# A graph kernel's edge softmax with its masks made once and fewer passes, and its first stage with column statistics, normalisation on ScalarE and one eviction in two on VectorE

### What does this kernel compute?

```python
h = maximum(layernorm(x), 0)
x = x + L0(h)        # three layers: sum over edges, scale, @ W + b, layernorm, relu between
h = maximum(layernorm(x), 0)
x = x + L1(h)        # two transformer convolutions:
    # alpha = (q[dst] * (k[src] + e)).sum(-1) / sqrt(C)      4 heads
    # expa  = exp(alpha - segment_max(alpha, dst)[dst])
    # attn  = expa / (segment_sum(expa, dst)[dst] + 1e-16)
    # out   = segment_sum(attn * (v[src] + e), dst) + x @ Wskip + bskip
```

### What was edited?

First stage: VectorE takes seven column statistics per item in place of sum, centring and sum of squares, joins their halves to a variance, and forms a reciprocal and a shift. ScalarE scales, shifts and clips each column into X, and no longer squares. VectorE moves the three-column part of the second product out of PSUM, and ScalarE the four-column part. Ring slots come free at normalisation, and stores and evictions are one item later. Softmax: the masks are made in the first score stage and kept, the subtraction and exponential go head by head, the product with the end mask goes because the backward scan takes a maximum in place of a sum, and 1e-16 is added inside two other passes. The output ring for edge features in the stage sage 1 has three slots in place of four.

```diff
--- before.py
+++ after.py
@@ -655,15 +655,17 @@
         R = sb("R", [P, ring, J, P])
         L = sb("L", [P, LB, UW])
         X = sb("X", [P, NB, UW])
-        SQ = sb("SQ", [P, 2, UW])
         hT = sb("hT", [P, 2, UW])
         O = sb("O", [P, OB, J, W0COLS])
-        total = sb("total", [P, 2, J])
-        ve, sd, rs = sb("ve", [P, 2, J]), sb("sd", [P, 2, J]), sb("rs", [P, 2, J])
+        stats = sb("stats", [P, J, nc.vector.BN_STATS_DIM])
+        total, apart, both = sb("total", [P, 4, J]), sb("apart", [P, J]), sb("both", [P, J])
+        ve, sd, rs, shift = (sb(n, [P, 2, J]) for n in ("ve", "sd", "rs", "shift"))
         psA, psB = st.psA, st.psB
         block = ctx.enter_context(nc.Block())
         wide = lambda ap: ap.rearrange("p (j d) -> p j d", d=P)
-        per_row = lambda ap: ap.unsqueeze(2).broadcast_to([P, J, P])
+
+        def source(i):
+            return R[:, i // 2 % ring, :, :] if i % 2 == 0 else wide(L[:, i // 2 % LB, :])
 
...
@@ -689,13 +691,14 @@
         def _(sp):
             def load(i):
                 if i // 2 >= LB:
-                    sp.wait_ge(s["sum"], i - 2 * LB + 1)
+                    sp.wait_ge(s["nm"], i - 2 * LB + 1)
                 for to, frm in loads[i]:
                     sp.dma_start(to, frm).then_inc(ld[i // 2 % LB], 16)
 
             def store(i):
                 u = i // 2
-                sp.wait_ge(s["o"], 2 * i + 2)
+                sp.wait_ge(s["o"], i + 1)
+                sp.wait_ge(s["o3"], i + 1)
                 if i % 2:
...
@@ -728,37 +731,45 @@
         def _(dve):
             own = Chain(dve, s["step"])
 
-            def enter(i):
+            def statistics(i):
                 u = i // 2
                 if i % 2 == 0:
-                    sem, n = landed(u)
-                    dve.wait_ge(sem, n)
-                    src = R[:, u % ring, :, :]
+                    dve.wait_ge(*landed(u))
                 else:
                     dve.wait_ge(ld[u % LB], need[i])
-                    src = wide(L[:, u % LB, :])
-                own.link(nc.vector.tensor_reduce(total[:, i % 2, :], src, AX.X, ALU.add))
-                if i >= NB:
-                    dve.wait_ge(s["tp"], 2 * (i - NB) + 2)
-                nc.vector.scalar_tensor_tensor(wide(X[:, i % NB, :]), per_row(total[:, i % 2, :]), -1.0 / P, src,
-                                               ALU.mult, ALU.add).then_inc(s["sum"], 1)
-                if i % 2 == 0:
-                    dve.wait_ge(s["sum"], i + 1)
-                    dve.sem_inc(s["xe"], 1)
+                for j in range(J):
+                    own.mark(nc.vector.bn_stats(stats[:, j, :], source(i)[:, j, :]))
 
             def variance(i):
-                dve.wait_ge(s["sq"], i // 2 + 1)
+
+                me, qe, mo, qo = (stats[:, :, k] for k in (1, 2, 4, 5))
+                own.wait()
+                own.mark(nc.vector.tensor_tensor(apart[:, :], me, mo, ALU.subtract))
+                own.mark(nc.vector.tensor_tensor(total[:, i % 4, :], me, mo, ALU.add))
+                own.link(nc.vector.tensor_tensor(both[:, :], qe, qo, ALU.add))
+                own.link(nc.vector.scalar_tensor_tensor(apart[:, :], apart[:, :], P / 4.0, apart[:, :],
+                                                        ALU.mult, ALU.mult))
                 if i >= 2:
                     dve.wait_ge(s["sd"], i - 1)
-                own.link(nc.vector.tensor_reduce(ve[:, i % 2, :], wide(SQ[:, i % 2, :]), AX.X, ALU.add))
-                nc.vector.tensor_scalar(ve[:, i % 2, :], ve[:, i % 2, :], 1.0 / P, EPS, ALU.mult, ALU.add
-                                        ).then_inc(s["ve"], 1)
-
-            def normalise(i):
+                nc.vector.tensor_tensor(ve[:, i % 2, :], both[:, :], apart[:, :], ALU.add).then_inc(s["ve"], 1)
+
+            def inverse(i):
                 dve.wait_ge(s["sd"], i + 1)
+                if i >= 2:
+                    dve.wait_ge(s["nm"], i - 1)
                 own.link(nc.vector.reciprocal(rs[:, i % 2, :], sd[:, i % 2, :]))
-                nc.vector.tensor_tensor(wide(X[:, i % NB, :]), wide(X[:, i % NB, :]), per_row(rs[:, i % 2, :]),
-                                        ALU.mult).then_inc(s["nm"], 1)
+                nc.vector.scalar_tensor_tensor(shift[:, i % 2, :], total[:, i % 4, :], -0.5, rs[:, i % 2, :],
+                                               ALU.mult, ALU.mult).then_inc(s["rs"], 1)
+                dve.wait_ge(s["rs"], i + 1)
+
+            def last_products_out(i):
+
+                h, (lo, n) = 1, HALVES[1]
+                if i >= OB:
+                    dve.wait_ge(sto[i % OB], 16 * (i // OB))
+                dve.wait_ge(s["y"], 2 * i + h + 1)
+                nc.vector.tensor_copy(O[:, i % OB, lo:lo + n, 0:P], wide(psB[:, 2 * (i % 2) + h, 0:n * P])
+                                      ).then_inc(s["o3"], 1)
 
             def node_aux(i):
...
@@ -769,68 +780,60 @@
 
             dve.wait_ge(st.slots_in, 16)
             own.link(nc.vector.tensor_copy(st.aux[:, :, 1], st.slot_n[:, :]))
-            for k in range(items + 2):
+            for k in range(items + 5):
+                if 2 <= k < items + 2:
+                    inverse(k - 2)
                 if k < items:
-                    enter(k)
-                if 1 <= k <= items and k % 2:
-                    variance(k - 1)
-                if k >= 2:
-                    normalise(k - 2)
-                    if k % 2:
-                        node_aux(k - 2)
+                    statistics(k)
+                    variance(k)
+                if 2 <= k < items + 2 and k % 2:
+                    node_aux(k - 2)
+                if k >= 5:
+                    last_products_out(k - 5)
 
         @block.scalar
         def _(act):
-            def squares(i):
-                act.wait_ge(s["sum"], i + 1)
-                if i % 2:
-                    if i >= 2:
-                        act.wait_ge(s["sd"], i - 1)
-                    for j in range(J):
-                        ins = act.activation(SQ[:, 1, j * P:(j + 1) * P], X[:, i % NB, j * P:(j + 1) * P], ACT.Square,
-                                             accum_out=ve[:, 1, j:j + 1])
-                    ins.then_inc(s["sq_n"], 1)
-                    return
+            def deviation(i):
+                act.wait_ge(s["ve"], i + 1)
                 if i >= 2:
-                    act.wait_ge(s["ve"], i // 2)
-                act.activation(SQ[:, 0, :], X[:, i % NB, :], ACT.Square).then_inc(s["sq"], 1)
-
-            def deviation(i):
-                if i >= 2:
-                    act.wait_ge(s["nm"], i - 1)
-                if i % 2:
-                    act.wait_ge(s["sq_n"], i // 2 + 1)
-                    act.activation(sd[:, 1, :], ve[:, 1, :], ACT.Sqrt, scale=1.0 / P, bias=st.eps[:, 0:1]
-                                   ).then_inc(s["sd"], 1)
-                    return
-                act.wait_ge(s["ve"], i // 2 + 1)
-                act.activation(sd[:, 0, :], ve[:, 0, :], ACT.Sqrt).then_inc(s["sd"], 1)
+                    act.wait_ge(s["rs"], i - 1)
+                act.activation(sd[:, i % 2, :], ve[:, i % 2, :], ACT.Sqrt, scale=1.0 / P, bias=st.eps[:, 0:1]
+                               ).then_inc(s["sd"], 1)
+
+            def normalise(i):
+                act.wait_ge(s["rs"], i + 1)
+                if i >= NB:
+                    act.wait_ge(s["tp"], 2 * (i - NB) + 2)
+                for j in range(J):
+                    ins = act.activation(X[:, i % NB, j * P:(j + 1) * P], source(i)[:, j, :], ACT.Relu,
+                                         scale=rs[:, i % 2, j:j + 1], bias=shift[:, i % 2, j:j + 1])
+                ins.then_inc(s["nm"], 1)
 
             def features(i):
                 for h, (lo, n) in enumerate(HALVES):
                     act.wait_ge(s["tp"], 2 * i + h + 1)
                     if i >= 2:
                         act.wait_ge(s["y"], 2 * (i - 2) + h + 1)
-                    act.activation(hT[:, i % 2, lo * P:(lo + n) * P], psA[:, 2 * (i % 2) + h, 0:n * P], ACT.Relu
+                    act.activation(hT[:, i % 2, lo * P:(lo + n) * P], psA[:, 2 * (i % 2) + h, 0:n * P], ACT.Copy
                                    ).then_inc(s["ht"], 1)
 
             def products_out(i):
                 if i >= OB:
                     act.wait_ge(sto[i % OB], 16 * (i // OB))
-                for h, (lo, n) in enumerate(HALVES):
-                    act.wait_ge(s["y"], 2 * i + h + 1)
-                    act.activation(O[:, i % OB, lo:lo + n, 0:P], wide(psB[:, 2 * (i % 2) + h, 0:n * P]),
-                                   ACT.Copy).then_inc(s["o"], 1)
-
-            for k in range(items + 4):
+                h, (lo, n) = 0, HALVES[0]
+                act.wait_ge(s["y"], 2 * i + h + 1)
+                act.activation(O[:, i % OB, lo:lo + n, 0:P], wide(psB[:, 2 * (i % 2) + h, 0:n * P]),
+                               ACT.Copy).then_inc(s["o"], 1)
+
+            for k in range(items + 5):
```

(115 more changed lines are left out.)

### What does the profiler show before the change?

How to read it: one execution, slowest core, us unless ns; L and a number is a source line. 1 busy time by engine, 2 the same in 40 slices (tenths; PEclk the granted TensorE clock), 3 DMA queues, 4 the chain that set the end, 5 groups by cost and what they waited for, 6 DMA issues and landing times. The chain is left out here.

```text
span 4494.8 us, 54167 instructions
## 1 busy us (share of the span) xinstructions
PE 3088.4 (69%) x13816; PEld 2035.7 (45%) x13816; DVE 3391.8 (75%) x8722; ACT 2224.8 (49%) x5811; POOL 2762.2 (61%) x2813
## 2 busy tenths in 40 slices
PE   7257776688873666648878688755767887466663
PEld 2145555466662444424444344434554444244441
DVE  9878886899966777668786577779976777775552
ACT  8257776688875888847776011102431111044441
POOL 0077775777747777477775777730017777257776
PEclk9689998899995666667888778877987788688886
DMA  5067776899976889769998566637985666287772
GB/s 153 25 203 253 252 257 215 248 326 323 332 250 216 299 297 302 263 233 358 358 351 306 179 206 209 210 116 266 374 309 183 212 205 212 83 302 255 254 254 83
DMA packets 523629, 1093.75 MB, mean 243 GB/s; under 512 B 144144, under 2 KB 248408, under 8 KB 522735
## 3 DMA queue, kind: packets, MB, share of 16 engines
q1 hardware_dynamic: 432406, 906.28, 59.2%
q0 software_dynamic: 90912, 184.01, 13.5%
HBM read 544.99 MB, written 583.13 MB: 251 GB/s over the span
## 5 line engine op out<-in xcount | busy, mean ns | idle before, releaser
L1884 PE MATMUL psB<-w,hsT 128*128 128x256 f32 x1568 | 565.3, 487 | 0.0
L1859 ACT ACTIVATE hsT<-psA 128x512 f32<-128x512 f32 x224 | 113.5, 542 | 906.7 <-PE psA L1870 897.6
L2112 POOL DMA_INDIRECT out<-C,node_i x392 | 387.5, 989 | 230.1 <-DVE C L2181 116.1
L921 POOL DMA_INDIRECT R<-t,src_i x392 | 398.2, 1016 | 148.1 <-issue 147.8
L683 POOL DMA_INDIRECT R<-in_x,xidx_i x392 | 394.0, 1005 | 141.4 <-issue 141.4
L921 POOL DMA_INDIRECT R<-t,gl_i x392 | 395.3, 1008 | 126.6 <-issue 126.3
L1430 POOL DMA_INDIRECT R<-t,gl_i x392 | 389.0, 992 | 126.7 <-issue 126.7
L1753 POOL DMA_INDIRECT H<-hx,gl_i x392 | 373.1, 952 | 119.5 <-issue 119.5
L1753 POOL DMA_INDIRECT H<-c,gl_i x392 | 372.9, 951 | 119.5 <-issue 119.2
L1884 PEld LDWEIGHTS psB<-w,hsT 128*128 128x128 f32 x1568 | 319.7, 230 | 145.4 <-issue 83.7
L1016 DVE SCALAR_TENSOR_TENSOR R<-R,cont 128x128 f32<-128x128 f32 x782 | 274.6, 351 | 100.0 <-DMA R<-t,gl_i 74.8
(11 more groups left out here) (419 smaller groups left out, 8250.6 us busy)
## 6 DMA issues: line engine op xcount, KB each, us to landing
sums<-R SPq DMA_DIRECT2D x224, 448.0 KB, 4.8
t<-O SPq DMA_DIRECT2D x112, 448.0 KB, 4.5
edge_emb<-E SPq DMA_DIRECT2D x112, 448.0 KB, 4.8
E<-edge_emb SPq DMA_DIRECT2D x112, 448.0 KB, 5.1
vj<-V SPq DMA_DIRECT2D x112, 448.0 KB
V<-vj SPq DMA_DIRECT2D x112, 448.0 KB, 6.8
t<-O SPq DMA_DIRECT2D x56, 462.0 KB, 2.8
xe<-R SPq DMA_DIRECT2D x56, 448.0 KB, 4.2
```

What stands on the lines that cost most here:

```text
L921: nc.gpsimd.indirect_dma_start(R[:, u % GB, j, :], None, table[:, :], bass.IndirectOffsetOnAxis(index[:, t:t + 1], 0)).then_inc(rows_in[u ...
L1884: ins = nc.tensor.matmul(bank[:, j * 2 * P:(j + 1) * 2 * P], hsT[:, v % 2, (lo + j) * P:(lo + j + 1) * P], st.w4[:, conv, 0:2 * P], start= ...
L2112: nc.gpsimd.indirect_dma_start(out[:, :], bass.IndirectOffsetOnAxis(st.node_i[:, t:t + 1], 0), C[:, u % OB, j * P:(j + 1) * P], None, boun ...
```

### What were the times without the change?

| what | us |
|---|---|
| median of three runs | 4487.82 |
| the profiled execution | 4496.66 |
| its span in the trace | 4494.8 |
| VectorE busy in the span | 3391.8 (75%) |
| TensorE busy in the span | 3088.4 (69%) |
| GpSimd busy in the span | 2762.2 (61%) |
| ScalarE busy in the span | 2224.8 (49%) |
| 231 to 773, the first stage: VectorE, TensorE, GpSimd, ScalarE busy | 452.54, 405.10, 393.85, 384.95 |
| 3004 to 3066, most of one softmax: VectorE busy | 51.85 |
| in one softmax: the pass that adds 1e-16, the reciprocal | 0.98, 9.95 |

### Did it help?

Run time went down by 0.78%.

The changed kernel took 4448.85 us (median of four, 4444.68 to 4449.89) beside 4483.0 us for the kernel before on the same chip (median of four, one run more than the three behind the 4487.82 us given ahead). The ratio is 0.9922, 95% interval 0.9907 to 0.9937.

The account below looks back on a forecast made before the run. GpSimd's issue of row gathers was taken to bound the first stage, and VectorE's chain the softmax. From 4487.8 us, 14.4 for the softmax and 3 for the first stage gave 4470.4; predicted 4471, range 4456 to 4484.

Parts of the forecast that it names:

- The softmax: Two softmax runs, VectorE's chain critical: masks 3.2 us, split subtraction 1.2, end-mask product 1.8, added constant 1.0; 7.2 saved, twice 14.4.
- The mask operations moved to the first score stage: Start of the first score stage: five mask operations, about 2.4 us, in which VectorE waits for rows anyway.
- The first stage is bound by GpSimd's gathers: First stage: issue of 392 row gathers keeps GpSimd busy 394.0 us; VectorE waits 40.5 us for rows.
- Frees an engine that already waits: First stage: taking subtracting, squaring, reducing and scaling passes off VectorE relieves an engine already waiting; stage given 3 us.
- The term of the first stage: First stage: the gain entered in the sum for its lighter VectorE work, 3 us.
- ScalarE's new work: First stage: ScalarE's seven scaled columns per item, 2.17 us; some 7.7 us for two items, below 8.75.
- The drain: End of the first stage: pipeline one item deeper but items shorter, so time after the last gather stays about equal.
- The smaller ring in sage 1: Second stage: the shorter edge-output ring should still clear, its slot being wanted two units later.
- The way to slower: First stage: column statistics over 2.6 us per item push VectorE past 8.75 us per unit; about 4510 us, chance 0.07.

### Why was the prediction wrong?

It forecast 4471 us, a gain of 17 on 4487.8; the kernel took 4448.85 us and gained 34 on 4483.0. In the traces some 15 us of the gain are the two softmax runs, as forecast, and 21.6 us are the first stage, which became shorter because its gathers were no longer held up by VectorE's passes with two operands in SBUF.

- **The softmax, right.** It was said that masks, end product, added constant and the split subtraction save 7.2 us in each of two runs, on a critical path that is VectorE alone. They saved 7.5 and 7.4 us, and with this part alone the kernel took 14 us less (4472.45 beside 4486.25). The mask operations moved to the first score stage cost nothing there: that stage took 517.4 us before and 516.6 after.
- **The first stage is bound by GpSimd's gathers, right.** It was said that they set its pace and that VectorE waits for them. After the change the idle time between gathers is the same 141.4 us, and VectorE waits 92.8 us for gathered rows where it waited 40.5.
- **"Frees an engine that already waits", so 3 us: the step that failed.** The term of the first stage was 3 us and measured 21.6. It was said that taking passes off VectorE gives almost nothing, as VectorE already waits for gathered rows. The step took a gather's length as fixed and asked only who waits for whom. But VectorE's centring and scaling passes, of 128x896 with two SBUF operands, held up the gathers that began 0.047 to 0.912 us after their start until the pass ended. In the kernel before 68 of 392 gathers were long for that, 23.7 us in sum, mean 1005 ns against a median of 944. After the change none was, mean 946, and the gathers from first to last took 489.2 us where they had taken 512.3. That is the main cause of what was missed. It was shown in two ways. With 56 products of two SBUF operands added, the changed kernel took 4478.97 us and its gathers 31 us more in sum; with 56 sums of one operand and the same length in their place it took 4452.20 us and no gather was long. And the kernel before with both passes turned into maxima of one operand and the same length took 4460.57 us beside 4490.66, with no long gather.
- **It could have been seen.** The prediction priced a gather at 1.25 us and a unit of seven at 8.75, which makes 490 us for 56 units. The stage's gathers spanned 512 us with no wait but issue. The 22 us between the two stood in the profile as a mean of 1005 ns beside a median of 944.
- **ScalarE's new work, under-sized but hidden.** Seven scaled and shifted columns were put at 2.17 us; they took 2.8. All of ScalarE's work for a unit was put at 7.7 us. Where nothing holds it up it takes 4.21 us an item, so 8.4 a unit, against the 8.75 that the gathers set; between 300 and 700 us ScalarE is busy for 97% of the time, and GpSimd already waits 4.3 us in sum for a ring slot that ScalarE frees. The estimate left more room than there was.
- **The drain, as said.** What follows the last gather was to stay about equal; from the start of the last gather to that of the first gather of sage 1, 29.9 us became 31.4. The smaller ring in sage 1 did not show: from its first gather to the first gather into fix_head (L1314 before, L1317 after) 533.7 us before and 532.8 after.
- **The way to slower, not met.** It wanted seven column statistics to cost over 2.6 us, with VectorE's wait for the output slot on top. They took 1.45 us. VectorE did wait 58.3 us in sum for output slots, and still 92.8 us for rows.

### What carries over to other kernels?

When a stage is bound by GpSimd issuing gathers, compare the mean length of a gather with its median or minimum. Here the gap (1005 against 944 ns) meant that another engine held them up, and the fix lay on that engine. Prefer passes of VectorE with one SBUF operand (statistics, reductions, or a second operand in PSUM), or give scaling and shifting to ScalarE, and do it for every such pass in the stage. Taking out one of two can give nothing, because the engine's rhythm shifts and the gathers fall on the remaining one more often: with the scaling alone left out the kernel before took 4487.23 us beside 4486.25, and 78 gathers began beside the centring pass where 46 had.

The changed kernel has more of this left. In sage 1, sage 2 and the residual stage its gathers take 1010, 1002 and 989 ns in the mean beside medians of 947 to 948, about 61 us of long gathers in sum. How much of that is on the critical path no run here shows.

### What did the runs show of the hardware?

- A gather (indirect transfer issued by GpSimd) that begins inside a VectorE pass of 128x896 with two SBUF operands, but for the very start of it, ends late by the time from 0.12 us after its start to that pass's end. This fits the 68 long gathers of the kernel before, the 47 with its scaling left out, and the 40 of the changed kernel with products added, each to within 0.02 us. The 0.12 us is read from these traces and holds for them alone.
- The order of the two starts decides which one is held up. In the kernel before 55 gathers that began within 0.043 us of the start of such a pass kept their 0.94 us, and the pass took 1.13 to 1.17 us in place of 1.09; from 0.047 us on the gather was held up. With the products added to the changed kernel the line lay elsewhere: there two gathers that began 0.007 and 0.009 us before the product were long already.
- A sum or maximum of the same size lengthens no gather: 315 gathers began beside one in the kernel before with its two passes turned into maxima, and the longest took 953 ns. The Trainium skill, page "SBUF — State Buffer", section "Who interferes with whom", says that such reductions never contend with GpSimd; the trace agrees. That section also tells of a probe in which `tensor_tensor` did not stall a transfer issued by GpSimd, and infers that making its descriptors needs only the write side; for the gathers here the measurement decides: they were held up by 31 us in sum.
- Nor does a pass that reads one operand from PSUM and writes into SBUF: 54 gathers began beside VectorE's copy of 128x384 out of PSUM in the changed kernel, none over 948 ns. In later stages of the kernel before, of 108 that began inside a sum or product with one operand in PSUM and one in SBUF none took over 949 ns, and all 87 that began inside a 128x896 product with both in SBUF were long.
- The same dose does not cost the same: 56 products at one place of the changed kernel cost 31 us of gather time, 224 passes of the kernel before 23.7 us. What counts is how many gathers begin inside a pass, and how early in it.
